# A graph network kernel: closing products, picks and word products in dealing changed

## Chip, cores and metric

One core of a Trainium2 chip runs the whole kernel. The metric is device time in microseconds. TensorE does the matrix products, VectorE, ScalarE and GpSimd the element-wise work, SyncE issues the DMAs.

## What is computed

```python
h = jnp.maximum(_layernorm(x), 0.0)
# block 1, over the edges (row, col) = (src, dst):
e = jnp.concatenate((h[row], h[col] - h[row]), axis=1)
m = batchnorm(jnp.einsum('ec,oc->eo', e, W))
x = x + jax.ops.segment_sum(m * jax.nn.sigmoid(m), row, num_segments=N)
# block 2, ten layers over the same edges:
H = jnp.maximum(_layernorm(x), 0.0)
Z = mix[0] * H
for l in range(1, 11):
    H = jax.ops.segment_sum(edge_weight[:, None] * H[src], dst, num_segments=N)
    Hn = jnp.linalg.norm(H, axis=1, keepdims=True)
    H = H / (Hn + EPS) * jnp.tanh(Hn + EPS)
    Z = Z + mix[l] * H
x = x + Z
```

N is 3125 nodes of 64 features, and there are 103125 edges, sorted by dst.

## The kernel before

Each engine has its own program, written out by hand, and runs it in order; semaphores alone tie the engines together. There are four stages.

**Tables.** Layernorm of x, the transposed edge list, the batch norm folded into the weights w_fold, and the node products p and q, for which a row of ones stands under the transposed features (h0t, row C, set on VectorE at L806). VectorE fills the tables of block numbers and of packed edge words (w_up, halves) meanwhile; L819 writes one of the halves.

**Dealing.** The edges lie in 806 columns of 128, in NG = 48 groups of G = 17 columns. Dealing sorts each group's edges by their source block of 128 nodes (NJ = 25 blocks), each edge to a slot given by its rank. For a group VectorE makes is_block, the one-hots of the blocks (L875). TensorE counts with it, by 17 products, how many edges of a block stand ahead of each edge (L1100, L1102). VectorE multiplies the counts with the one-hots (L881), reduces them to ranks (L891), and makes is_over, not_over (L901, L902) and rank_x (L904, semaphore rank_ready). Then the picks is_rank, one-hots of 128 ranks for each of the 17 columns: VectorE makes BY_DVE = 10 of them in two fives (rank_columns, L866) and ScalarE the other seven (L630, one each, and one L636 over all). GpSimd multiplies the two 32-bit words of each edge with not_over and is_over (L458, L460) and these with the block one-hots, for 25 blocks (L465, 850 elements) and for the next two (L468); semaphore values_ready. TensorE multiplies picks and words (L1114 and L1117, 17 products each: group_dealt), and ScalarE evicts the sums (L642, L645, L649: group_out). VectorE's loop runs over g = -2 to 47 and works on three groups at once: is_block of group g + 2, counts and ranks of g + 1, picks of g. TensorE's step i counts group i and then deals group i - 2. is_block has three buffers, the others two.

**Edges.** For each of the 25 source blocks the dealt edges are gone through in batches of up to four tiles of 128 edges, 325 batches in all. VectorE makes the picks of nodes (node_picks, L940), TensorE transposes them (L1137, L1138) and makes the pre-activations (L1144 to L1147), ScalarE evicts (L671) and applies silu (L676), VectorE multiplies the destination picks with the weights (L965), GpSimd splits the messages into halves (L584, L586), and TensorE adds the messages (L1166) and the adjacency (L1176) of the batch two before. The adjacency of a block is summed in PSUM in seven chunks of 512 destination nodes (the last of 53, which shares bank 7 with the message sums). A chunk's bank is opened by a product with zeros (L1174, for bank 7 L1163) and closed by another (L1180) after the last batch that touches it, which DONE_AT lists; then ScalarE and VectorE evict it (chunk_high L659, chunk_low L926) and it goes to HBM. The next source block's first batch waits at L1163 for the eviction of bank 7.

**Layers.** Ten layers of dense products with the adjacency, read from HBM (L1229).

Of the kernel before, what the change touches and what calls it, by code (L numbers as in the profile page):

```python
# [9 lines left out]
ALU = mybir.AluOpType  # L10
# [4 lines left out]
C = 64  # L15
P = 128
# [15 lines left out]
G = 17  # L32
# [86 lines left out]

BLOCKS = [-(-nd // P) for _, nd in CHUNKS]  # L120
# [26 lines left out]
BY_DVE = 10  # L147
# [3 lines left out]
def gnn_kernel(nc, x_d, src_d, dst_d, ew_d, w_d, gamma_d, beta_d, mean_d, var_d, mix_d, out_d):  # L151
# [10 lines left out]
    with ctx:  # L162
# [31 lines left out]
        def carve(shape, dt):  # L194
# [124 lines left out]
        blocks_ready, ahead_ready, ahead_used, rank_ready, pool_step = (  # L319
            sem(n) for n in ("blocks_ready", "ahead_ready", "ahead_used", "rank_ready", "pool_step"))  # L320
# [122 lines left out]
        def _(pool):  # L443
# [6 lines left out]

            for g in range(NG):
                b = g % 2
                own = words[:, g * G:(g + 1) * G, :]
                mine = slot_words[b][:, 0:2 * G * SLOTS].rearrange("p (k t s) -> p k t s", k=2, s=SLOTS)
                first = over_blocks(g)[0]
                n_over = min(2, NJ - first)
                pool.wait_ge(rank_ready, g + 1)
                nc.gpsimd.tensor_tensor(words_in[b], own, not_over[b].unsqueeze(2).to_broadcast([P, G, 2]), ALU.mult  # L458
                                        ).then_inc(pool_step, 1)
                nc.gpsimd.tensor_tensor(words_over[b], own, is_over[b].unsqueeze(2).to_broadcast([P, G, 2]), ALU.mult  # L460
                                        ).then_inc(pool_step, 1)
                pool.wait_ge(pool_step, 2 * (g + 1))
                if g >= 2:
                    pool.wait_ge(group_dealt, g - 1)
                nc.gpsimd.tensor_tensor(mine[:, :, :, 0:NJ], is_block[g % 3].unsqueeze(1).to_broadcast([P, 2, G, NJ]),  # L465
                                        words_in[b].rearrange("p t k -> p k t").unsqueeze(3).to_broadcast([P, 2, G, NJ]), ALU.mult
                                        ).then_inc(values_ready, 1)
                nc.gpsimd.tensor_tensor(mine[:, :, :, NJ:NJ + n_over],  # L468
                                        is_block[g % 3][:, :, first:first + n_over].unsqueeze(1).to_broadcast([P, 2, G, n_over]),
                                        words_over[b].rearrange("p t k -> p k t").unsqueeze(3).to_broadcast([P, 2, G, n_over]),  # L470
                                        ALU.mult).then_inc(values_ready, 1)
# [253 lines left out]
        def _(dve):  # L725
# [80 lines left out]
            nc.vector.memset(h0t[C:C + 1, :], 1.0)  # L806
# [56 lines left out]
            def rank_columns(g, t0, t1):  # L863

                for t in range(t0, t1):
                    last = nc.vector.scalar_tensor_tensor(out=is_rank[g % 2][:, t, :], in0=iota_h, scalar=rank_x[g % 2][:, t:t + 1],  # L866
                                                          in1=ones, op0=ALU.is_equal, op1=ALU.mult)
                last.then_inc(rank_dve_ready, 1)

            for g in range(-2, NG):  # L870
# [21 lines left out]
                if g >= 0:  # L892
                    rank_columns(g, BY_DVE // 2, BY_DVE)
                if 0 <= g1 < NG:
# [162 lines left out]
        def _(pe):  # L1057
# [24 lines left out]
            pe.wait_ge(w_folded, 3)  # L1082
# [70 lines left out]
            def add_batch(n):  # L1153
# [10 lines left out]
                for u, (g, _, _) in enumerate(tiles):  # L1164
                    edges = edge_src[n % DEEP][:, u, :]
                    last = nc.tensor.matmul(ps[7][:, 0:2 * C], edges, msg16[n % DEEP][:, u, :], start=False, stop=False)  # L1166
                    for c, col, w0, wide in window_pieces(g):
# [7 lines left out]
                        for h in range(2):  # L1175
                            last = nc.tensor.matmul(bank, edges, edge_dst[n % DEEP][:, u, w0:w0 + wide, 1 - h],  # L1176
                                                    start=False, stop=False)
                for _, c in DONE_AT.get(n, ()):
                    whole = ps[CHUNK_BANK[c % 3]][:, :] if c < NC - 1 else ps[7][:, 0:LAST_AT + TOP]
# [88 lines left out]
```

## Time and profile before

| | us |
|---|---|
| median of 3 runs (1698.56 to 1707.71) | 1699.05 |
| the profiled execution | 1696.59 |
| its span, first to last instruction | 1695.0 |
| TensorE busy | 1459.1 (86%) |
| VectorE busy | 1132.5 (67%) |
| ScalarE busy | 648.4 (38%) |
| GpSimd busy | 470.4 (28%) |

Tables run to 59.5 us, dealing to 347.1, a gap of stores and loads to 363.8, the edge stage to about 943, the layers to the end. In the rows below PE is TensorE, PEld its weight load, DVE VectorE, ACT ScalarE, POOL GpSimd. Consecutive instructions of an engine overlap in these rows: a matmul of 512 columns stands there with 377 ns, but the next starts about 215 ns after it. So costs on a busy engine are read from start to start.

### The profile page before, as it was taken

What the parts mean: (1) busy time and instruction counts of PE and PEld (TensorE: products, weight loads), DVE (VectorE), ACT (ScalarE), POOL (GpSimd) and SP (SyncE); (2) the same over time, 40 slices, a digit from 0 to 9 for tenths busy, and PEclk for the clock granted to TensorE, in tenths of its full rate; (3) what the DMA queues carried; (4) which work ended last, traced back from release to release, by engine and by line L of the source; (5) the groups of instructions that cost most, each with busy time, mean ns of one, the idle gap of its engine ahead of it and who ended that gap; (6) DMA issues with size and microseconds to landing.
All of it is one profiled execution on the core that took longest, in us unless ns stands there. A gap on an engine that the chain in (4) does not pass through costs nothing.

```text
span 1695.0 us, 47983 instructions
## 1 busy us (share of the span) xinstructions
PE 1459.1 (86%) x18794; PEld 1016.5 (60%) x18794; DVE 1132.5 (67%) x3247; ACT 648.4 (38%) x1678; POOL 470.4 (28%) x851
## 2 busy tenths in 40 slices
PE   3566666659999999999999588999999999999996
PEld 3455555549999889889999333444444444444442
DVE  7999999957777777777777534454553544544544
ACT  1455555536666666666666111111111111111111
POOL 0244444425565555555555100000000000000000
PEclk9789889979999999999999799999999999999998
DMA  2300000046555566555564699989989998898984
GB/s 52 78 14 3 4 4 3 4 159 236 214 212 210 199 231 237 218 205 204 205 236 156 249 425 422 352 332 350 341 321 351 338 347 329 340 347 333 355 328 165
DMA packets 84445, 385.95 MB, mean 228 GB/s; under 512 B 30651, under 2 KB 33930, under 8 KB 53258
## 3 DMA queue, kind: packets, MB, share of 16 engines
q1 hardware_dynamic: 84234, 383.15, 60.9%
q8 instruction: 131, 2.15, 0.5%
q14 instruction: 80, 0.66, 0.1%
HBM read 339.21 MB, written 43.91 MB: 226 GB/s over the span
## 4 chain that ended last, share of the span: by engine, by line
PE 67%; issue 10%; DMA 7%; POOL 7%; DVE 6%; ACT 1%; SPq 0%; POOLq 0%; DVEq 0%; ACTq 0%
PE bank L1229 34%; PE bank L1176 7%; DMA arena<-adjacency 6%; PE bank L1137 4%; POOL arena L465 4%; PE bank L1166 4%; PE bank L1138 3%; PE bank L1144 2%; PE bank L1146 2%; PE bank L1147 2%; PE bank L1145 2%; PE bank L1180 2%; PE bank L1174 2%; POOL arena L458 1%; POOL arena L468 1%
## 5 line engine op out<-in xcount | busy, mean ns | idle before, releaser
L1229 PE MATMUL bank<-arena,hh_all 128*128 128x512 f16 (+1 forms) x3500 | 685.3, 353 | 36.9 <-ACTq L685 20.0
L1229 PEld LDWEIGHTS bank<-arena,hh_all 128*128 128x128 f16 x3500 | 302.6, 98 | 391.4 <-DMA arena<-adjacency 29.6
L671 ACT ACTIVATE arena<-bank 128x512 f16<-128x512 f32 x325 | 191.2, 588 | 207.3 <-PE bank L1138 194.3
L1176 PE MATMUL bank<-arena 128*128 128x96 f16 (+15 forms) x2978 | 246.0, 200 | 1.0 <-issue 0.8
L965 DVE TENSOR_TENSOR arena<-bank,arena 128x384 f32<-128x384 f32 x325 | 177.4, 546 | 82.2 <-PE bank L1138 80.9
L1176 PEld LDWEIGHTS bank<-arena 128*128 128x128 f16 x2978 | 211.9, 97 | 18.3 <-issue 0.7
L586 POOL TENSOR_TENSOR arena<-arena 128x256 f16<-128x256 f32 x325 | 212.1, 652 | 25.9
L1166 PE MATMUL bank<-arena 128*128 128x128 f16 x1274 | 217.1, 218 | 0.9 <-POOL arena L586 0.9
L866 DVE SCALAR_TENSOR_TENSOR arena<-arena 128x128 f16<-128x128 f16 x480 | 204.1, 486 | 0.0
L1021 DVE TENSOR_REDUCE n_sq<-square 128x4 f32<-128x256 f32 (+1 forms) x70 | 27.3, 390 | 258.1 <-ACT square L705 256.6
L584 POOL CAST arena<-arena 128x256 f16<-128x256 f32 x325 | 127.8, 393 | 230.8 <-ACT arena L676 228.3
L1144 PE MATMUL bank<-arena 128*128 128x64 f16 x1274 | 184.8, 194 | 2.5 <-issue 1.4
L1146 PE MATMUL bank<-arena 96*128 96x64 f16 x1274 | 184.7, 193 | 0.8 <-issue 0.8
L1147 PE MATMUL bank<-arena 96*128 96x64 f16 x1274 | 184.6, 193 | 0.9 <-issue 0.9
L1145 PE MATMUL bank<-arena 128*128 128x64 f16 x1274 | 184.7, 193 | 0.4 <-issue 0.4
L940 DVE TENSOR_SCALAR arena<-arena 128x1024 f16<-128x1024 f16 x325 | 176.5, 543 | 9.5 <-DMA arena<-slot_rows 9.5
L1137 PE MATMUL bank<-arena 128*128 128x128 f16 x1274 | 169.3, 220 | 11.9 <-DVE arena L940 11.9
L1138 PE MATMUL bank<-arena 96*128 96x96 f16 x1274 | 166.2, 207 | 0.0
L630 ACT ACTIVATE arena<-arena 128x128 f16<-128x128 int16 x336 | 103.4, 388 | 128.8 <-DVE arena L904 128.8
L926 DVE SCALAR_TENSOR_TENSOR arena<-arena,bank 128x512 f16<-128x512 f16 (+1 forms) x175 | 107.9, 617 | 65.3 <-ACT arena L659 65.1
L705 ACT ACTIVATE square<-bank 128x256 f32<-128x256 f32 (+1 forms) x70 | 25.1, 359 | 288.9 <-PE bank L1199 288.9
L1138 PEld LDWEIGHTS bank<-arena 96*128 96x128 f16 x1274 | 124.6, 98 | 17.7
(182 smaller groups left out, 2438.4 us busy)
## 6 DMA issues: line engine op xcount, KB each, us to landing
arena<-adjacency SPq DMA_DIRECT2D x192, 1280.0 KB, 8.0
arena<-slot_rows SPq DMA_DIRECT2D x44, 1632.0 KB, 11.1
adjacency<-arena SPq DMA_DIRECT2D x25, 1536.0 KB, 5.9
arena<-slot_rows SPq DMA_DIRECT2D x4, 1600.0 KB, 9.3
arena<-slot_rows SPq DMA_DIRECT2D x2, 1664.0 KB, 9.6
slot_rows<-arena SPq DMA_DIRECT2D x74, 0.5 KB
arena<-q_halves SPq DMA_DIRECT2D x47, 24.0 KB
p_rows<-hh_all SPq DMA_DIRECT2D x1, 800.0 KB, 5.3
```

Source lines behind the costliest of these rows:

```text
L586: nc.gpsimd.tensor_tensor(msg16[n % DEEP][:, 0:nt, C:2 * C], whole_msg, msg16[n % DEEP][:, 0:nt, 0:C], ALU.subtract).then_inc(msg_ready, 1)
L671: nc.scalar.activation(edge_src[n % DEEP][:, 0:nt, :], ps[0][:, 0:nt * P].rearrange("p (t b) -> p t b", b=P), ACT.Copy).then_inc(src_out, 1)
L866: last = nc.vector.scalar_tensor_tensor(out=is_rank[g % 2][:, t, :], in0=iota_h, scalar=rank_x[g % 2][:, t:t + 1], in1=ones, op0=ALU.is_eq ...
L1137: nc.tensor.matmul(ps[0][:, u * P:(u + 1) * P], by_src[u], ident_h, start=True, stop=True)
L1138: last = nc.tensor.matmul(ps[2 + n % 2][:, u * W:(u + 1) * W], by_dst[u], ident_h[0:W, 0:W], start=True, stop=True)
L1144: nc.tensor.matmul(pre, by_src[u], p_block[:, a, 0:C], start=True, stop=False)
L1145: nc.tensor.matmul(pre, by_src[u], p_block[:, a, C:2 * C], start=False, stop=False)
L1146: nc.tensor.matmul(pre, by_dst[u], q_window[0:W, g, 0:C], start=False, stop=False)
L1147: last = nc.tensor.matmul(pre, by_dst[u], q_window[0:W, g, C:2 * C], start=False, stop=True)
L1166: last = nc.tensor.matmul(ps[7][:, 0:2 * C], edges, msg16[n % DEEP][:, u, :], start=False, stop=False)
L1176: last = nc.tensor.matmul(bank, edges, edge_dst[n % DEEP][:, u, w0:w0 + wide, 1 - h], start=False, stop=False)
L1229: last = nc.tensor.matmul(ps[ACC[c]][:, 0:nd], hh[r0 % 2][part][:, j, :], a[:, part, :], start=(j == 0 and part == 0), stop=(j == NJ - 1 a ...
```

## The change

Three things. The closing products with zeros are gone; the last real product into a chunk carries the stop flag (CLOSES lists them). VectorE's picks are a tensor-scalar comparison, without the multiplication by ones, and there are eight, so that ScalarE makes nine. The four products of words and one-hots move from GpSimd to VectorE (give_words), behind the second half of the picks and ahead of is_over; GpSimd sets h0t's row of ones in VectorE's place, and TensorE waits for a fourth count of w_folded.

```diff
+CLOSES = {(n, max(u for u, (g, _, _) in enumerate(BATCHES[n][1]) if any(p[0] == c for p in window_pieces(g))), c)
+          for n, done in DONE_AT.items() for _, c in done}
...
-BY_DVE = 10
+BY_DVE = 8
...
@@ GpSimd
-            for g in range(NG):
-                b = g % 2
...
-                pool.wait_ge(rank_ready, g + 1)
-                nc.gpsimd.tensor_tensor(words_in[b], own, not_over[b].unsqueeze(2).to_broadcast([P, G, 2]), ALU.mult
-                                        ).then_inc(pool_step, 1)
...
+            pool.wait_ge(iotas_ready, 5)
+            nc.gpsimd.memset(h0t[C:C + 1, :], 1.0).then_inc(w_folded, 1)
@@ VectorE
-            nc.vector.memset(h0t[C:C + 1, :], 1.0)
...
                 for t in range(t0, t1):
-                    last = nc.vector.scalar_tensor_tensor(out=is_rank[g % 2][:, t, :], in0=iota_h, scalar=rank_x[g % 2][:, t:t + 1],
-                                                          in1=ones, op0=ALU.is_equal, op1=ALU.mult)
+                    last = nc.vector.tensor_scalar(is_rank[g % 2][:, t, :], iota_h, rank_x[g % 2][:, t:t + 1], None, ALU.is_equal)
                 last.then_inc(rank_dve_ready, 1)
+
+            def give_words(g):
...
+                dve.wait_ge(rank_ready, g + 1)
+                nc.vector.tensor_tensor(words_in[b], own, not_over[b].unsqueeze(2).to_broadcast([P, G, 2]), ALU.mult
+                                        ).then_inc(words_ready, 1)
+                nc.vector.tensor_tensor(words_over[b], own, is_over[b].unsqueeze(2).to_broadcast([P, G, 2]), ALU.mult
+                                        ).then_inc(words_ready, 1)
+                dve.wait_ge(words_ready, 2 * (g + 1))
+                if g >= 2:
+                    dve.wait_ge(group_dealt, g - 1)
+                nc.vector.tensor_tensor(mine[:, :, :, 0:NJ], is_block[g % 3].unsqueeze(1).to_broadcast([P, 2, G, NJ]),
+                                        words_in[b].rearrange("p t k -> p k t").unsqueeze(3).to_broadcast([P, 2, G, NJ]), ALU.mult
+                                        ).then_inc(values_ready, 1)
+                nc.vector.tensor_tensor(mine[:, :, :, NJ:NJ + n_over],
...
                 if g >= 0:
                     rank_columns(g, BY_DVE // 2, BY_DVE)
+                    give_words(g)
@@ TensorE
-            pe.wait_ge(w_folded, 3)
+            pe.wait_ge(w_folded, 4)
...
                             last = nc.tensor.matmul(bank, edges, edge_dst[n % DEEP][:, u, w0:w0 + wide, 1 - h],
-                                                    start=False, stop=False)
-                for _, c in DONE_AT.get(n, ()):
-                    whole = ps[CHUNK_BANK[c % 3]][:, :] if c < NC - 1 else ps[7][:, 0:LAST_AT + TOP]
-                    last = nc.tensor.matmul(whole, zeros_h[:, 0:P], zeros_h[:, 0:CHUNK if c < NC - 1 else LAST_AT + TOP],
-                                            start=False, stop=True)
+                                                    start=False, stop=(h == 1 and (n, u, c) in CLOSES))
                 last.then_inc(batch_added, 1)
```

VectorE's queue in the steady part of dealing, one group before, with the semaphores that an instruction waits for:

```order
L875 TENSOR_TENSOR arena<-arena 128x425 [waits values_ready]
L881 TENSOR_TENSOR arena<-bank,arena 128x425 [waits blocks_ready,ahead_ready]
L866 SCALAR_TENSOR_TENSOR arena<-arena 128x128 [waits group_dealt,rank_ready]
L866 SCALAR_TENSOR_TENSOR arena<-arena 128x128 x4
L891 TENSOR_REDUCE arena<-arena 128x17 [waits ahead_used]
L866 SCALAR_TENSOR_TENSOR arena<-arena 128x128 x5
L901 TENSOR_SCALAR arena<-arena 128x17 [waits rank_act_ready,values_ready,dve_step]
L902 TENSOR_SCALAR arena<-arena 128x17
L904 SCALAR_TENSOR_TENSOR arena<-arena 128x17 [waits dve_step]
```

The same piece of VectorE's queue with the change, from the ahead product on; the lines have other numbers there, L849 is a pick, L861, L863, L868 and L871 are the products of words, L911 is rank_x:

```order
L887 TENSOR_TENSOR arena<-bank,arena 128x425 [waits blocks_ready,ahead_ready]
L849 TENSOR_SCALAR arena<-arena 128x128 [waits group_dealt,rank_ready]
L849 TENSOR_SCALAR arena<-arena 128x128 x3
L897 TENSOR_REDUCE arena<-arena 128x17 [waits ahead_used]
L849 TENSOR_SCALAR arena<-arena 128x128 x4
L861 TENSOR_TENSOR arena<-arena 128x34 [waits rank_ready]
L863 TENSOR_TENSOR arena<-arena 128x34
L868 TENSOR_TENSOR arena<-arena 128x34x25 [waits group_dealt,words_ready]
L871 TENSOR_TENSOR arena<-arena 128x34x2
L908 TENSOR_SCALAR arena<-arena 128x17 [waits rank_act_ready,values_ready,dve_step]
L909 TENSOR_SCALAR arena<-arena 128x17
L911 SCALAR_TENSOR_TENSOR arena<-arena 128x17 [waits dve_step]
```

The four word products stand ahead of L908, and with it ahead of rank_x.

TensorE's queue before, in the edge stage, where the first chunk of the first source block ends:

```order
L1166 MATMUL bank<-arena 128x128
L1176 MATMUL bank<-arena 128x49 x2
L1174 MATMUL bank<-arena 128x512
L1176 MATMUL bank<-arena 128x47 x2
L1180 MATMUL bank<-arena 128x512
L1137 MATMUL bank<-arena 128x128 [waits dst_ready,src_out,picks_ready]
```

The same place with the change (L1173 is the message product, L1183 the adjacency's, L1181 the opening one, L1144 the next batch's first):

```order
L1173 MATMUL bank<-arena 128x128
L1183 MATMUL bank<-arena 128x49 x2
L1181 MATMUL bank<-arena 128x512
L1183 MATMUL bank<-arena 128x47 x2
L1144 MATMUL bank<-arena 128x128 [waits dst_ready,src_out,picks_ready]
```

One product of 512 columns has left the queue, and nothing has come for it.

## Rows read from the trace of the kernel before

**Rows 1.** Busy time by stage: stretch, its us, each engine (instructions), PEclk, DMA, GB/s

```profile
59.50:347.10 287.60, 180.45 (x2414) 152.37 (x2414) 284.46 (x769) 164.96 (x551) 129.71 (x192) 0.89 0.06 14
...
363.80:943.00 579.20, 562.15 (x12246) 522.13 (x12246) 431.12 (x871) 365.78 (x824) 339.73 (x650) 0.99 0.57 207
```

**Rows 2.** In order of time, VectorE, a group: start us, us, line, operation

```profile
207.11 0.18 DVE L904 SCALAR_TENSOR_TENSOR arena<-arena 128x17 f32<-128x17 f32 x1
207.21 0.60 DVE L875 TENSOR_TENSOR arena<-arena 128x425 f16<-128x425 f32 x1
207.72 0.59 DVE L881 TENSOR_TENSOR arena<-bank,arena 128x425 f32<-128x425 f32 x1
208.23 2.87 DVE L866 SCALAR_TENSOR_TENSOR arena<-arena 128x128 f16<-128x128 f16 x5
211.02 0.58 DVE L891 TENSOR_REDUCE arena<-arena 128x17 f32<-128x425 f32 x1
211.53 1.39 DVE L866 SCALAR_TENSOR_TENSOR arena<-arena 128x128 f16<-128x128 f16 x5
212.84 0.16 DVE L901 TENSOR_SCALAR arena<-arena 128x17 f32<-128x17 f32 x1
...
213.03 0.18 DVE L904 SCALAR_TENSOR_TENSOR arena<-arena 128x17 f32<-128x17 f32 x1
```

**Rows 3.** In order of time, GpSimd in the same group

```profile
208.19 1.62 POOL L465 TENSOR_TENSOR arena<-arena 128x850 f32<-128x850 f16 x1
```

**Rows 4.** VectorE's groups by form, 363 to 372 us: shapes, count, busy us, mean ns, idle

```profile
L940 DVE TENSOR_SCALAR arena<-arena 128x1024 f16<-128x1024 f16 x4 | 1.9, 479 | 9.5 <-DMA arena<-slot_rows 9.5
...
L940 DVE TENSOR_SCALAR arena<-arena 128x512 f16<-128x512 f16 x1 | 0.3, 350 | 0.0
```

**Rows 5.** In order of time, VectorE in the tables

```profile
38.26 1.98 DVE L819 TENSOR_TENSOR arena<-arena 128x816 f16<-128x816 f32 x1
```

**Rows 6.** In order of time, ScalarE in the group of rows 2

```profile
207.32 2.15 ACT L630 ACTIVATE arena<-arena 128x128 f16<-128x128 int16 x7 [2.47 <-DVE arena L904]
209.51 0.95 ACT L636 ACTIVATE arena<-arena 128x896 f16<-128x896 f16 x1
...
210.56 0.26 ACT L649 ACTIVATE arena<-bank 54x128 f16<-54x128 f32 x1
```

**Rows 7.** In order of time, TensorE in the same group: dealing, then counting

```profile
207.09 0.92 PE L1114 MATMUL bank<-arena 128*128 128x54 f16 x17 [2.69 <-DVE arena L866]
...
209.98 1.88 PE L1102 MATMUL bank<-arena 128*128 128x400 f16 x16
```

**Rows 8.** Busy time and granted clock (third from the end) of that stretch

```profile
207.09:210.40 3.31, 3.31 (x37) 2.92 (x38) 3.31 (x7) 3.05 (x9) 2.72 (x4) 0.50 0.03 7
```

**Rows 9.** One line, L904: ns min/median/max, first and last start

```profile
L904 DVE SCALAR_TENSOR_TENSOR arena<-arena x48: 175/177/179, 65.1 to 342.7; 128x17 f32<-128x17 f32 x48
```

**Rows 10.** In order of time, VectorE and ScalarE in the tables

```profile
32.67 2.73 DVE L806 MEMSET arena<- 1x3200 f32 x1 [0.72 <-DVE arena L804]
...
48.11 1.54 ACT L619 ACTIVATE hh_all<-hh_all 128x1600 f16<-128x1600 f32 x1
...
53.18 1.82 DVE L848 SCALAR_TENSOR_TENSOR hh_all<-hh_all 128x1600 f16<-128x1600 f32 x1
```

**Rows 11.** One line, L1180: ns min/median/max, first and last start, forms

```profile
L1180 PE MATMUL bank<-arena x175: 238/377/382, 374.2 to 942.6; 128*128 128x512 f16 x150, 128*128 128x181 f16 x25
```

**Rows 12.** In order of time, TensorE: a closing product and two batches' first products

```profile
601.92 0.38 PE L1180 MATMUL bank<-arena 128*128 128x512 f16 x1
602.13 0.22 PE L1137 MATMUL bank<-arena 128*128 128x128 f16 x1
...
603.64 0.22 PE L1137 MATMUL bank<-arena 128*128 128x128 f16 x1
```

**Rows 13.** TensorE's waits, 380 to 920 us: in total, times, longest

```profile
PE bank L1163 <- ACT arena L671: 5.6, 16, 0.4
PE bank L1163 <- DVE z_acc L954: 1.8, 3, 0.7
```

More of the change, by code:

```diff
@@ L317, in gnn_kernel @@
         alone, moved = sem("alone"), sem("moved")
-        blocks_ready, ahead_ready, ahead_used, rank_ready, pool_step = (
-            sem(n) for n in ("blocks_ready", "ahead_ready", "ahead_used", "rank_ready", "pool_step"))
+        blocks_ready, ahead_ready, ahead_used, rank_ready, words_ready = (
+            sem(n) for n in ("blocks_ready", "ahead_ready", "ahead_used", "rank_ready", "words_ready"))
         values_ready, rank_dve_ready, rank_act_ready, group_dealt, group_out = (
@@ L448, in _ @@
             nc.gpsimd.iota(group_i[:, 0, :], pattern=[[STEP * SPELL - 1, NG // SPELL], [STEP, SPELL]], base=0, channel_multiplier=0).then_inc(iotas_ready, 1)
-            for g in range(NG):
-                b = g % 2
[L453 to L456, printed above, removed]
-                pool.wait_ge(rank_ready, g + 1)
-                nc.gpsimd.tensor_tensor(words_in[b], own, not_over[b].unsqueeze(2).to_broadcast([P, G, 2]), ALU.mult
-                                        ).then_inc(pool_step, 1)
[L460 to L471, printed above, removed]
+            pool.wait_ge(iotas_ready, 5)
+            nc.gpsimd.memset(h0t[C:C + 1, :], 1.0).then_inc(w_folded, 1)
             pool.wait_ge(pq_stored, 48)
@@ L865, in rank_columns @@
                 for t in range(t0, t1):
-                    last = nc.vector.scalar_tensor_tensor(out=is_rank[g % 2][:, t, :], in0=iota_h, scalar=rank_x[g % 2][:, t:t + 1],
-                                                          in1=ones, op0=ALU.is_equal, op1=ALU.mult)
+                    last = nc.vector.tensor_scalar(is_rank[g % 2][:, t, :], iota_h, rank_x[g % 2][:, t:t + 1], None, ALU.is_equal)
                 last.then_inc(rank_dve_ready, 1)
+            def give_words(g):
+                b = g % 2
+                own = words[:, g * G:(g + 1) * G, :]
+                mine = slot_words[b][:, 0:2 * G * SLOTS].rearrange("p (k t s) -> p k t s", k=2, s=SLOTS)
+                first = over_blocks(g)[0]
+                n_over = min(2, NJ - first)
+                dve.wait_ge(rank_ready, g + 1)
[10 more added lines that the diff above has]
+                nc.vector.tensor_tensor(mine[:, :, :, NJ:NJ + n_over],
+                                        is_block[g % 3][:, :, first:first + n_over].unsqueeze(1).to_broadcast([P, 2, G, n_over]),
+                                        words_over[b].rearrange("p t k -> p k t").unsqueeze(3).to_broadcast([P, 2, G, n_over]),
+                                        ALU.mult).then_inc(values_ready, 1)
             for g in range(-2, NG):
```

## The prediction

> **What bounds the kernel now.** I read the busy time and the granted clock stage by stage, then one group of dealing and one batch of the edge stage in order of time. The reader should see that two stages have different limits. In dealing (59.5 to 347.1 us) VectorE is busy 284.46 us of 287.60 and TensorE 180.45 [rows 1]: VectorE sets the pace. In the edge stage (363.8 to 943.0) TensorE is busy 562.15 us of 579.20 while VectorE has 431.12, ScalarE 365.78 and GpSimd 339.73 [rows 1]: TensorE sets the pace, at a granted clock of 0.99. The layers behind it and the 16.7 us of stores and loads between the two stages are not touched and only start earlier.
>
> One group of dealing takes VectorE 5.92 us (from the L904 at 207.11 to the next at 213.03), without a gap [rows 2]. Its ten picks on L866 come in two fives. The second five take 1.31 us to the start of what follows (211.53 to 212.84), 0.26 each. The first five take 2.79 us (208.23 to 211.02), and exactly then GpSimd's large product L465 runs, 1.62 us [rows 3]. One pick stands still behind that product, so GpSimd's work costs VectorE 1.48 us in each group although VectorE waits for none of its results.
>
> **Dealing, VectorE's new group.** Costs are from start to start, since a row's duration overlaps the next start by about 0.08 us.
> - Kept: is_block L875 0.51, ahead product L881 0.51, reduction L891 0.51, is_over and not_over 0.19 and the dependent rank_x 0.10 [rows 2]. Sum 1.82 us.
> - Eight picks in place of ten, as a tensor-scalar of 128 half-precision elements with a pointer. The same form stands on L940: 479 ns for 1024 elements and 350 ns for 512 [rows 4], that is 0.25 ns an element and a fixed 0.22. For 128 elements I get 0.25 long, 0.17 from start to start. Eight cost 1.36 us. The other end is that they keep L866's undisturbed 0.26: 2.08 us.
> - The word products. Two small ones of 34 elements: 0.10 each, and the second has to finish before the large one starts, 0.20 + 0.05 for a wait of two semaphores; together 0.38 with rounding up. The large one has 850 elements: L875 shows that a broadcast product with mixed types goes at (0.60 - 0.18)/(425 - 17) = 1.03 ns an element against L904 [rows 2], so 0.51 + 425 x 1.03 = 0.95 us. The one of 68 elements is 0.14. Sum 1.47 us. The trace has one row that speaks for a dearer product: L819, 816 elements with half-precision elements four apart, took 1.98 us [rows 5], 2.4 ns an element. I take the cheap price, since the new operands run over neighbouring elements as L875's do, and keep L819's as the upper end (another 1.1 us).
>
> The new group is 1.82 + 1.36 + 1.47 = 4.65 us if nothing else is later. The 1.48 us of stalls are gone with GpSimd's products; GpSimd has nothing left to do in this stage.
>
> **What is late next in dealing.** ScalarE gets nine picks for seven. Its seven take 2.19 us to the start of L636 (207.32 to 209.51), 0.29 for each one more; L636 grows from 896 to 1152 elements, at most 0.27 us on its 0.95; from its start to the end of the evictions, L649's, it is 1.31 us now [rows 6]. That is 2.77 + 1.31 + 0.27 = 4.35 us, and it starts when L904's result is there. So ScalarE fits into 4.65 us with 0.3 to spare and is the floor of any further gain. Its picks are ready 2.80 + 1.22 = 4.0 us after L904's end, the word products 4.3 us after it, so TensorE's dealing of a group now starts on VectorE's word products, no longer on its picks. In the stretch granted half the clock, 1.2 GHz, TensorE needs 4.8 us for a dealing and the counting behind it (207.09 to 211.86) [rows 7, 8]. Its counting result is due at VectorE's L881 two groups later, 9.7 us after L904; 4.3 + 4.8 = 9.1, so even the slow stretch leaves 0.6 us. That cover would fail if TensorE stayed at 1.2 GHz, where 4.8 is above 4.65: it would cost 0.1 us in each group.
>
> The new waits of VectorE in dealing stand in front of the word products: for rank_ready (its own, long past), for its own small products (counted) and for group_dealt of two groups before, some 5 us past. Behind them on VectorE are is_over and rank_x, on which ScalarE waits; that is in the 4.65.
>
> Of 48 groups 46 go at the steady pace (48 times L904 from 65.1 to 342.7 us [rows 9]; the last interval is a short one, of 5.4). They save 46 x 1.27 = 58.4 us. The group ahead of the last, without L875, saves the same 1.3; the last is then set by ScalarE (4.2 us in place of 4.4) and saves 0.2. **Dealing: 59.9 us.**
>
> **The memset of h0t.** On VectorE L806 holds 2.73 us [rows 10]. VectorE has no idle time from there to 57 us that another engine sets: the q16 rows it needs at L848 (53.18) were there at 49.65 (L619's end) [rows 10], 3.5 us early, and they come earlier too, since TensorE's products wait for the folded weights behind L806. On GpSimd the memset follows the iotas in the first microseconds and may take ten times as long unseen. The fourth count of w_folded adds nothing. **2.7 us.**
>
> **The closing products.** There are 175 on L1180, 150 of 512 columns and 25 of 181 [rows 11]. One of 512 holds TensorE 0.21 us (601.92 to 602.13) [rows 12]; one of 181 is 0.14 us shorter by its duration (the 238 and the 377 ns in [rows 11]), 0.08. Sum 150 x 0.215 + 25 x 0.08 = 34.2 us. The flag on the last real product costs nothing: it adds no instruction. Is all of it on the path? TensorE's whole waiting for ScalarE and VectorE at L1163 is 7.4 us in this stage [rows 13], at the change from one source block to the next. The batch from 602.13 to 603.64 has no closing product at all and runs in 1.51 us without waiting [rows 12], so the other engines already keep up with what the changed batches become. On the average VectorE needs 431 us of a stage that shrinks to 545. The bounds are 0 (every closed sum is waited for by its evictions, which then set the pace) and 34.2; I take 34.2, since the eviction of a closed chunk is two batches ahead of the bank's next use. **34.2 us.**
>
> **Sum.** 59.9 + 2.7 + 34.2 = 96.8 us. The profiled execution took 1696.59 us (1.6 of it outside its span of 1695.0) and becomes 1599.8. The median shown is 1699.05, 2.5 above it, pulled by a third value of 1707.71; I put the new time between the two readings of it (1599.8 and 1602.3), at **1601**.
>
> **Rivals.**
> 1. *ScalarE becomes the bound.* If picks or products are cheaper than my rows, VectorE falls below 4.35 us and ScalarE, whose nine picks and larger L636 come each group, sets about 4.38: 46 x 0.28 = 13 us more, 1588. Against it: L940's fixed part already gives 0.17 for a pick.
> The Trainium skill (VectorE: DVE Perf Modes, on the TRN2 errata) prices a VectorE instruction at 58 cycles and its elements over the mode's rate, 0.09 us for a pick in the four-wide mode; by it VectorE would need 4.0 us and this rival would be the result. By that rule the old pick would take 0.19 us; the undisturbed ones stand 0.26 apart [rows 2], so this trace does not bear it out for this form.
> 2. *The picks are not faster in the new form* (0.26 each): 8 x 0.09 = 0.72 us a group, 34 us, 1635. Against it L940; for it that L940 is eight times as long.
> 3. *The word products go at L819's pace:* 1.1 us a group, 51 us, 1652.
> 4. *The edge stage gives part back:* the evictions or the message chain turn up in place of the closing products. Half to all of 34 us: 1618 to 1635. For it: the 7.4 us of waits show that the chain at a block's end is already longer than its cover. Against it: the batch without a closing product.
> 5. *TensorE's order bites in dealing:* its dealing starts later in the group, and counting is late whenever the clock is down. 0.1 to 0.3 us a group: 1606 to 1615.
> 6. *Slower than before.* One mechanism: VectorE's 850-element product, whose output rows have gaps and whose two inputs are both broadcast, runs at several cycles an element. The other gains are worth 96/47 = 2.05 us a group, so from 3.0 us for that product (3.5 ns an element, nearly twice GpSimd's 1.62 us) the change loses. At 3.5 us it would be 47 x 2.55 = 120 us, 1721. No row of this trace is near that.
>
> **How the numbers follow.** My forecast (with rival 5's lower part), 1592 to 1611: 0.60. Rival 1: 0.07. Rival 2: 0.08. Rival 3: 0.06. Rival 4: 0.12. Rest of 5: 0.05. Rival 6: 0.02. The range 1587 to 1632 holds the forecast, rival 1, rival 5 and most of rival 4 and cuts through rival 2; it leaves out rivals 3 and 6. A measurement of this kernel can tell about 0.5% from no change, 8.5 us. All cases but the last are further below than that: faster 0.97, same 0.01, slower 0.02.
>
> **What would show it.** Between two rank_x on VectorE 4.6 to 4.7 us; picks some 0.25 us long and none held up; the large word product 1.0 us long; ScalarE idle 0.2 to 0.4 us in each group, waiting on rank_x; TensorE's first dealing product released by VectorE's word products. VectorE's memset row gone and the first is_block near 56.8. The edge stage 545 us long at the full granted clock, with still some 7 us of waits at the opening product of each block; if they grow by 10 or more, rival 4 holds. I am wrong at the picks if they are 0.34 long, at the products if that row is near 2 us, and at the order if VectorE waits at the ahead product.

## The result: 62 us faster, not 100

The changed kernel takes 1638.77 us (median of 4, 1636.4 to 1645.8) against 1701.07 before (median of 4): ratio 0.9635, 95% interval 0.9593 to 0.9677. The forecast was 1601, with a range of 1587 to 1632. It is faster, as forecast, but the time is 7 us above the range's upper end.

The profiled execution is the slowest of the four, 1645.8 us with a span of 1644.1. Busy time by stage, in the columns of [rows 1] (dealing, edge stage, layers):

```profile
56.20:280.10 223.90, 156.33 (x2425) 132.38 (x2426) 218.61 (x867) 203.17 (x647) 0.00 (x0) 0.99 0.08 18
296.68:865.70 569.02, 535.13 (x12071) 510.81 (x12071) 426.62 (x871) 366.44 (x824) 340.68 (x650) 0.98 0.58 211
885.70:1644.10 758.40, 701.68 (x4000) 322.74 (x4000) 344.77 (x1470) 103.35 (x280) 0.00 (x0) 0.97 0.86 329
```

And the layers of the kernel before:

```profile
963.00:1695.00 732.00, 692.44 (x4000) 320.98 (x4000) 344.47 (x1470) 103.39 (x280) 0.00 (x0) 0.99 0.90 340
```

| stretch | before | after | difference | forecast |
|---|---|---|---|---|
| start to the first is_block | 59.5 | 56.2 | -3.3 | -2.7 |
| to the first node pick of the edge stage | 304.3 | 240.5 | -63.8 | -59.9 |
| to TensorE's first product of the layers | 599.2 | 589.0 | -10.2 | -34.2 |
| layers, to the end | 732.0 | 758.4 | +26.4 | 0 |

Tables and dealing gave a little more than forecast. The edge stage gave less than a third of its term. And the layers, which the prediction set aside as "not touched", lost 26 us with the same 4000 products.

**Dealing.** One group of the changed kernel on VectorE in order of time:

```profile
203.16 0.18 DVE L911 SCALAR_TENSOR_TENSOR arena<-arena 128x17 f32<-128x17 f32 x1
203.25 0.60 DVE L881 TENSOR_TENSOR arena<-arena 128x425 f16<-128x425 f32 x1
203.76 0.59 DVE L887 TENSOR_TENSOR arena<-bank,arena 128x425 f32<-128x425 f32 x1
204.27 0.73 DVE L849 TENSOR_SCALAR arena<-arena 128x128 f16<-128x128 f16 x4
204.92 0.59 DVE L897 TENSOR_REDUCE arena<-arena 128x17 f32<-128x425 f32 x1
205.43 0.73 DVE L849 TENSOR_SCALAR arena<-arena 128x128 f16<-128x128 f16 x4
206.07 0.18 DVE L861 TENSOR_TENSOR arena<-arena 128x34 f32<-128x34 f32 x1
206.18 0.18 DVE L863 TENSOR_TENSOR arena<-arena 128x34 f32<-128x34 f32 x1
206.40 1.04 DVE L868 TENSOR_TENSOR arena<-arena 128x850 f32<-128x850 f16 x1
207.36 0.23 DVE L871 TENSOR_TENSOR arena<-arena 128x68 f32<-128x68 f16 x1
207.50 0.17 DVE L908 TENSOR_SCALAR arena<-arena 128x17 f32<-128x17 f32 x1
...
207.70 0.18 DVE L911 SCALAR_TENSOR_TENSOR arena<-arena 128x17 f32<-128x17 f32 x1
```

It answers to [rows 2]: 4.54 us in place of 5.92. A pick stands 0.16 us from the next (204.27 to 204.92 for four), the large word product 0.96. ScalarE and TensorE in the same group:

```profile
203.37 2.74 ACT L614 ACTIVATE arena<-arena 128x128 f16<-128x128 int16 x9 [0.25 <-DVE arena L911]
```

```profile
203.11 0.63 PE L1121 MATMUL bank<-arena 128*128 128x54 f16 x17 [1.31 <-DVE arena L871]
```

ScalarE is idle for 0.25 us and waits for rank_x; TensorE's dealing is released by VectorE's last word product. All intervals between two L911 behind the first are 4.54 or 4.55 us, up to the last one of 4.03.

**The edge stage.** What TensorE waits for in the changed kernel, 320 to 855 us (total us, times, longest), to set beside [rows 13]:

```profile
PE bank L1170 <- DVE z_acc L961: 9.4, 16, 1.0
PE bank L1152 <- issue: 3.9, 3, 2.0
PE bank L1145 <- issue: 3.5, 3, 1.2
PE bank L1144 <- issue: 3.2, 3, 1.6
PE bank L1183 <- issue: 3.2, 3, 1.7
PE bank L1153 <- issue: 2.0, 2, 1.8
...
PE bank L1170 <- DVE arena L972: 1.1, 1, 1.1
...
PE bank L1170 <- ACT arena L655: 0.7, 2, 0.3
PE bank L1170 <- POOL arena L570: 0.7, 2, 0.3
```

Two things have grown. The waits at each block's opening product L1170 are 11.9 us against 7.4. And the waits put down to "issue", where no semaphore holds TensorE, are 18.4 us in all (with three smaller rows of 1.1, 0.8 and 0.7), against 5.5 in the same stretch of the kernel before.

**The layers.** TensorE in order of time where its loop jumps back, in the changed kernel:

```profile
1183.01 0.82 PE L1232 MATMUL bank<-arena,hh_all 128*128 128x53 f16 x24
1187.82 1.46 PE L1232 MATMUL bank<-arena,hh_all 128*128 128x512 f16 x3 [3.99 <-DVE turn_lo L999]
1190.56 1.01 PE L1232 MATMUL bank<-arena,hh_all 128*128 128x512 f16 x2 [1.28 <-issue]
```

and at such a jump in the kernel before:

```profile
1261.04 5.17 PE L1229 MATMUL bank<-arena,hh_all 128*128 128x53 f16 x43
```

Before, the products run on through the jump. Now TensorE stands still for 4.0 us, makes three products and stands still for 1.3 us. The loop runs four times, with three jumps back; the stalls of 4.0 to 5.9 us are at 1183.8, 1331.3 and 1478.4. The record of the jump itself, an instruction of TensorE's sequencer (PEldq), shows it most directly. It has four executions, the last of which does not jump; after the name come the shortest, the median and the longest in ns, before and after:

```profile
L1242 PEldq COMPARE_BRANCH  x4: 76/210/231, 1261.3 to 1678.5; - x4
```

```profile
L1245 PEldq COMPARE_BRANCH  x4: 76/4230/6069, 1183.3 to 1627.3; - x4
```

A jump that took 0.21 to 0.23 us takes 4.2 to 6.1. The granted clock follows: it is full ahead of the stall, half behind it, and full again 10 us later:

```profile
1176.00:1184.00 8.00, 7.12 (x87) 4.03 (x83) 5.55 (x22) 1.99 (x5) 0.00 (x0) 1.00 0.92 352
1185.20:1195.30 10.10, 6.20 (x15) 2.09 (x16) 3.24 (x15) 0.73 (x3) 0.00 (x0) 0.50 0.13 28
1196.00:1206.00 10.00, 10.00 (x49) 4.40 (x48) 3.37 (x20) 1.27 (x4) 0.00 (x0) 1.00 0.84 322
```

The page's row on the queue that brings instructions tells where to look. Before, and after:

```profile
q8 instruction: 131, 2.15, 0.5%
```

```profile
q8 instruction: 157, 2.57, 0.6%
```

One packet is 2.15 MB / 131 = 16.4 KB. The changed kernel has 350 TensorE instructions fewer (175 products, each with its weight load) and fetches 26 packets more. The Trainium skill (Runtime: NRT & Kernel Launch, Instruction fetch mechanics) says that an engine's instructions come in blocks of 16 KiB, which are 256 instructions, that TensorE's memory holds 128 KiB of them, which is eight blocks, that the next block is fetched while the current one runs, and that a taken branch to a block outside those held waits until it is fetched. The packets agree in size.

They agree in number too. TensorE has 38567 records in the trace before and 38217 after, and 3 x 1635 of each are repeats of the loop. What is left fills 131.5 and 130.1 blocks. So the kernel before fetched each block once, and the changed one fetched 27 of its 157 again: nine at each of the three jumps.

From this comes theory A. In the compiled program TensorE's layer loop has 1635 instructions, 6.4 blocks. The blocks' borders were found by numbering TensorE's records in the trace in order of time: all eighteen such gaps of 0.5 us or more in the edge stage of the changed kernel lie at number 193 modulo 256. By that numbering the loop began 87 instructions into a block before and touched seven blocks. Taking out 350 instructions moves its start to 249 into a block, 7 ahead of the border, and it touches eight. With the block fetched ahead that is one more than the eight that fit, so the first blocks would be gone at every jump.

### The profile page after: what moved, and what is told of

It is laid out like the page before. It is cut to its first block, busy times and chain, and to the rows that moved or that the text cites. A ratio compares the mean times of both kernels' runs of the same rounds, so it can differ in the third digit from the quotient of the medians.

```text
span 1644.1 us, 47633 instructions
## 1 busy us (share of the span) xinstructions
PE 1411.1 (86%) x18619; PEld 981.1 (60%) x18619; DVE 1058.1 (64%) x3342; ACT 687.2 (42%) x1774; POOL 344.4 (21%) x660
## 4 chain that ended last, share of the span: by engine, by line
PE 68%; ACT 12%; DVE 9%; DMA 7%; issue 4%; POOL 0%; SPq 0%; DVEq 0%; POOLq 0%; ACTq 0%
PE bank L1232 37%; ACT arena L614 7%; PE bank L1183 7%; DMA arena<-adjacency 6%; PE bank L1144 4%; PE bank L1173 4%; ACT arena L620 3%; PE bank L1145 3%; PE bank L1154 2%; PE bank L1151 2%; PE bank L1153 2%; PE bank L1152 2%; PE bank L1181 2%; DMA arena<-slot_rows 1%; DVE arena L871 1%
## 5 line engine op out<-in xcount | busy, mean ns | idle before, releaser
L1232 PE MATMUL bank<-arena,hh_all 128*128 128x512 f16 (+1 forms) x3500 | 694.6, 356 | 53.8 <-ACTq L669 20.0
L1232 PEld LDWEIGHTS bank<-arena,hh_all 128*128 128x128 f16 x3500 | 304.3, 99 | 415.6 <-issue 39.5
L1183 PE MATMUL bank<-arena 128*128 128x96 f16 (+15 forms) x2978 | 248.6, 201 | 4.0 <-issue 4.0
L1183 PEld LDWEIGHTS bank<-arena 128*128 128x128 f16 x2978 | 213.5, 97 | 23.1 <-issue 5.4
L1173 PE MATMUL bank<-arena 128*128 128x128 f16 x1274 | 219.0, 219 | 1.7 <-POOL arena L570 0.9
L1144 PE MATMUL bank<-arena 128*128 128x128 f16 x1274 | 171.0, 221 | 15.9 <-DVE arena L947 12.6
L947 DVE TENSOR_SCALAR arena<-arena 128x1024 f16<-128x1024 f16 x325 | 173.0, 532 | 11.0 <-DMA arena<-slot_rows 11.0
L614 ACT ACTIVATE arena<-arena 128x128 f16<-128x128 int16 x432 | 131.4, 388 | 31.6 <-DVE arena L911 31.6
L1144 PEld LDWEIGHTS bank<-arena 128*128 128x128 f16 x1274 | 123.6, 98 | 16.9 <-issue 16.5
```

The costliest lines, as they stand in the source:

```text
L614: last = nc.scalar.activation(apart[:, t - BY_DVE, :], iota16, ACT.Abs, bias=rank_x[g % 2][:, t:t + 1], scale=-1.0)
L1144: nc.tensor.matmul(ps[0][:, u * P:(u + 1) * P], by_src[u], ident_h, start=True, stop=True)
L1232: last = nc.tensor.matmul(ps[ACC[c]][:, 0:nd], hh[r0 % 2][part][:, j, :], a[:, part, :], start=(j == 0 and part == 0), stop=(j == NJ - 1 a ...
```

## The experiments

All runs are set against the kernel before on the same chip. "Edge" is from TensorE's first to its last product of the stage, "layers" from its first product to the end, both from each run's profiled execution.

| kernel | median us | ratio (interval) | edge | layers |
|---|---|---|---|---|
| changed kernel | 1638.8 | 0.9635 (0.9593 to 0.9677) | 568.4 | 758.3 |
| closing products alone removed | 1708.2 | 1.0039 (1.0025 to 1.0053) | 566.1 | 759.1 |
| dealing alone changed | 1631.9 | 0.9596 (0.9580 to 0.9612) | 580.7 | 731.9 |
| changed, 12 waits ahead of the layers | 1613.5 | 0.9489 (0.9464 to 0.9514) | 563.4 | 733.5 |
| changed, 4 waits ahead of the layers | 1643.8 | 0.9670 (0.9653 to 0.9687) | 564.0 | 759.9 |
| before, 100 waits ahead of the layers | 1719.9 | 1.0135 (1.0097 to 1.0172) | 580.5 | 751.0 |
| changed, closing products of 16 columns | 1616.7 | 0.9511 (0.9494 to 0.9528) | 558.5 | 734.8 |
| changed, 65 waits ahead of the edges | 1613.5 | 0.9480 (0.9457 to 0.9503) | 562.3 | 733.6 |
| changed, 129 waits ahead of the edges | 1613.3 | 0.9484 (0.9467 to 0.9501) | 559.1 | 733.5 |
| scalar picks alone | 1655.1 | 0.9731 (0.9704 to 0.9757) | 582.1 | 733.4 |
| products on VectorE alone | 1696.8 | 0.9975 (0.9962 to 0.9988) | 581.1 | 734.4 |
| dealing changed, two closing products | 1668.8 | 0.9806 (0.9779 to 0.9833) | 607.3 | 742.4 |
| changed, 12 waits, seven picks | 1614.1 | 0.9504 (0.9476 to 0.9532) | 559.9 | 733.5 |

**The two parts apart.** The first kernel is the one before without closing products; the second is the changed one with them.

```diff
 # closing products alone removed, from the kernel before
-                                                    start=False, stop=False)
-                for _, c in DONE_AT.get(n, ()):
...
+                                                    start=False, stop=(h == 1 and (n, u, c) in CLOSES))
```

> The kernel before with the closing products alone removed (the stop flag on the last real product), dealing as it was. My prediction's term would give 34 us less than before, about 1665. Theory A, from the trace of the changed kernel: 350 fewer TensorE instructions (a weight load and a product each) move the start of TensorE's layer loop to 8 instructions ahead of the end of a block of 256 instructions, so that the loop's 1635 instructions touch eight blocks in place of seven; each of the three jumps back then stalls TensorE by 4 to 6 us twice and the granted clock falls to half for 7 to 10 us. By it the layers take 758 us in place of 732, the edge stage some 590 in place of 599, and the whole is slower than before: about 1715. Theory B (what is slow is tied to the moved dealing: transfers or caches that meet at another time): layers stay at 732.

```diff
 # dealing alone changed, from the changed kernel
-                                                    start=False, stop=(h == 1 and (n, u, c) in CLOSES))
+                                                    start=False, stop=False)
+                for _, c in DONE_AT.get(n, ()):
...
```

> The changed kernel with the closing products put back: only dealing and the memset are changed. If removing them is worth 34 us in the changed kernel this is 34 us slower than it, 1673. Theory A: TensorE's loop starts where it did, layers 732 us, edge stage 599, dealing 67 us shorter, so 1634: faster than the changed kernel although it does 175 products more. Theory B: layers near 758.

Taking away 175 products makes the kernel before slower, 1708 against 1701, with dealing as it was: theory A's sign, though 7 us under its figure. Of these the edge stage explains half: it gave 12.5 us (578.6 to 566.1) where 9 were expected. Putting them back makes the changed kernel faster, 1632 against 1639. The layers follow the closing products (759 without, 732 with) and not dealing. Theory B falls.

**The loop's place.** Twelve and four wait instructions on a value that is long there, where TensorE is idle for 20 us between the edges and the layers. (Pairs of waits go into one instruction, so the code has 26 and 10 calls.)

```diff
+            for _ in range(26):
+                pe.wait_ge(batch_added, NB)
             pe.sem_inc(unit_used, RING)
```

> The changed kernel with 12 more wait instructions on TensorE, on a semaphore value that is long there, ahead of the layers, where TensorE is idle for 20 us anyway. Theory A: the loop's start moves from 8 instructions ahead of a block's end to some 4 behind it; it touches seven blocks; the three stalls and clock drops go: layers 732 to 736 us, whole about 1615. Theory B: as the changed kernel, 1639.

> The same with 4 wait instructions in place of 12. Theory A: the loop's start still lies in the old block, eight blocks: 1639 as the changed kernel, 23 us slower than with 12. If the extra waits themselves helped (TensorE or another engine gets time), 4 would give a third of the gain, 1631. Theory B: 1639 for both.

Eight wait instructions decide 30 us: 1613.5 with twelve, 1643.8 with four. The waits of TensorE from 1050 to 1560 us, with twelve and with four:

```profile
PE bank L1202 <- DVE turn_lo L999: 4.9, 7, 0.7
PE bank L1234 <- DMA arena<-adjacency: 2.9, 5, 1.2
```

```profile
PE bank L1234 <- issue: 11.7, 4, 4.8
PE bank L1234 <- DVE turn_lo L999: 8.9, 2, 4.6
PE bank L1202 <- DVE turn_lo L999: 4.9, 7, 0.7
...
```

The row with 8.9 us is of the same kind as the one with "issue": both hold stalls at the jump, whose own record takes 4.4 to 4.9 us with four waits and 0.21 to 0.23 with twelve. The page counts 130 packets of instructions with twelve waits:

```profile
q8 instruction: 130, 2.13, 0.5%
```

and 157 with four, as in the changed kernel. The twelve-wait kernel is 25 us faster than the changed one and beats both kernels of this study.

The same shift was then made in the kernel before, which needs nothing else to become slow:

```diff
+            for _ in range(202):
+                pe.wait_ge(batch_added, NB)
             pe.sem_inc(unit_used, RING)
```

> The kernel before with 100 more wait instructions (on a value long there) on TensorE ahead of the layers, where it is idle for 20 us. Nothing else changes. Theory A (the layer loop's place in blocks of 256 instructions): the loop's start moves from 87 to 187 instructions into its block, so that its 1635 instructions touch eight blocks in place of seven; layers 758 in place of 732, 157 packets of instructions in place of 131, whole about 1727 against 1701. Theory B (the place plays no part): 1701 to 1703.

1719.9 against 1700.2: the cause is the place, not what was removed. It is 7 us less than expected, and the trace says why: here only the second and third of the three jumps stalled, for 5.4 and 5.5 us. The packets agree: 150, where its instructions fill 131.9 blocks, so 18 were fetched again, nine for each stalled jump. Why the first jump did not stall was not found.

```profile
PE bank L1231 <- DVEq L1045: 5.5, 1, 5.5
PE bank L1231 <- issue: 5.4, 1, 5.4
```

Over all kernels of this study the loop starts 5, 58, 87 or 122 instructions into a block and runs free, or 187, 249 or 253 and stalls (187 at two jumps of three). A loop of 1635 instructions begins to touch an eighth block from 158 on (7 x 256 - 1635 = 157).

**The edge stage.** Its "issue" waits lie at borders of blocks. Theory S says that the closing products had given TensorE's instructions time to arrive, theory P that the instruction which falls on the border decides. Short closing products keep every instruction's place and take the time away; waits ahead of the stage move all places. Two closing products give more time.

```diff
 # closing products of 16 columns, from the changed kernel
+                for _, c in DONE_AT.get(n, ()):
+                    whole = ps[CHUNK_BANK[c % 3]][:, 0:16] if c < NC - 1 else ps[7][:, 0:16]
+                    last = nc.tensor.matmul(whole, zeros_h[:, 0:P], zeros_h[:, 0:16],
+                                            start=False, stop=True)
```

> The changed kernel with closing products of 16 columns in place of 512, so TensorE has as many instructions as before, each at the same place in its block, but without their time (150 x 0.19 us less). Layers: loop where it was, 732. Edge stage: theory S (TensorE, without the long products, runs through its instructions faster than blocks of them arrive, wherever the border falls): some 18 us of stalls at block borders as in the changed kernel, edge stage about 568. Theory P (which instruction falls on the border decides): 7 us of stalls as in the kernel before, edge stage about 555. Whole: S 1619, P 1606.

```diff
 # 65 and 129 wait instructions, from the changed kernel
+            for _ in range(130):   # 258
+                pe.wait_ge(group_out, NG)
             pe.wait_ge(zeros_ready, 1)
```

> The changed kernel with 65 wait instructions on TensorE ahead of the edge stage (idle there for 12 us). The layer loop then starts 58 instructions into a block: seven blocks, layers 732. In the edge stage every border lies 65 instructions earlier in the code. Theory S: again 15 to 20 us of stalls, whole 1613. Theory P: the stalls change with the place, 5 to 20 us, whole 1600 to 1615.

> The same with 129 wait instructions: loop start 122 into a block, layers 732. Theory S: stalls of 15 to 20 us as with 65, whole 1613. Theory P: another sum than with 65, by more than 4 us.

```diff
 # two closing products; 162 wait instructions ahead of the layers
                 for _, c in DONE_AT.get(n, ()):
...
+                    nc.tensor.matmul(whole, zeros_h[:, 0:P], zeros_h[:, 0:CHUNK if c < NC - 1 else LAST_AT + TOP],
+                                     start=False, stop=False)
                     last = nc.tensor.matmul(whole, zeros_h[:, 0:P], zeros_h[:, 0:CHUNK if c < NC - 1 else LAST_AT + TOP],
                                             start=False, stop=True)
```

> Changed dealing, with two closing products for each chunk in place of none, and waits ahead of the layers that put the loop back to its old place in its block. Against the version with one closing product (1632 us): 175 products more are 34 us of TensorE's time. Theory S (long products give the blocks of instructions time to arrive): the stalls at block borders fall from 8 us to 0 to 4 and the waits at the opening product too, whole 1656 to 1660. If stalls have nothing to do with long products: 1666 and more.

The stalls at block borders over the stage, in us: the sum of the gaps of more than 0.3 us between TensorE's records at numbers 193 to 196 modulo 256, one figure for each run's profile:

```
two closing products                           2.4
one (before; before with 100 waits;
  scalar picks; products; dealing alone)       6.3    7.8    9.2    7.5    7.7
one of 16 columns                             12.3
none (changed; 4 waits; 12 waits; closing
  products alone removed; seven picks)        19.2   19.2   19.2   19.2   15.2
none, borders moved by 65 and by 129          16.0   15.5
```

Each long product that goes adds to the stalls. Moving the borders by 65 or 129 instructions changes them by no more than they differ at one place (19.2 and 15.2; the waits ahead of the layers do not move the borders of the edge stage). That is theory S in the main. The short products are not quite the same as none: their 12.3 us lie 3 below the lowest figure without any, and their edge stage, 558.5 us, lies nearer to what theory P gave (555) than to theory S (568). This remainder was not taken apart.

The whole with two closing products, 1668.8 us, missed the 1656 to 1660 expected by theory S and lies where its rival was expected. The stages tell why. The edge stage is 26.6 us longer than with one closing product (607.3 and 580.7), not 34, and the stalls fell to 2.4, as theory S says. Another 14 us came behind it: the longer row of waits ahead of the layers took 3 us more, and the layers took 742 us in that profile, with jumps of 0.23 us or less but more waiting for the adjacency's transfers (24.8 us beyond the first wait, 17.2 with dealing alone changed). Why the transfers were later was not found. TensorE's waits from 320 to 855 us there:

```profile
PE bank L1170 <- ACT arena L655: 3.6, 12, 0.4
...
PE bank L1170 <- DVE z_acc L961: 0.6, 1, 0.6
```

The waits at L1170 go the same way: 4.2 us with two, 7.5 with one, 11.5 with none (twelve waits ahead of the layers). So part of the closing products' time was time in which TensorE would have waited anyway.

**Dealing, taken apart.** Scalar picks alone in the kernel before, and word products on VectorE alone with ten picks in the old form:

```diff
 # scalar picks alone
-                    last = nc.vector.scalar_tensor_tensor(out=is_rank[g % 2][:, t, :], in0=iota_h, scalar=rank_x[g % 2][:, t:t + 1],
-                                                          in1=ones, op0=ALU.is_equal, op1=ALU.mult)
+                    last = nc.vector.tensor_scalar(is_rank[g % 2][:, t, :], iota_h, rank_x[g % 2][:, t:t + 1], None, ALU.is_equal)
 # products on VectorE alone, from the changed kernel with closing products
-BY_DVE = 8
+BY_DVE = 10
... and the two lines above the other way round
```

> The kernel before with the scalar form of the picks alone: ten on VectorE, seven on ScalarE, products of words on GpSimd, closing products kept. By my prices a pick falls from 0.26 to 0.16 us and one pick in each group still stands still behind GpSimd's large product (1.48 us): a group of dealing 5.92 - 10 x 0.10 = 4.9 us, 46 us less in all, 1655. Rival: the scalar form and GpSimd stand in each other's way more often (the ranks come earlier, GpSimd's other products block picks too): 5.4 us a group, 1676.

> The kernel before with the products of words on VectorE and the memset on GpSimd, but ten picks in the old form and the closing products kept. The stall of 1.48 us a group goes and the products come (1.38 us as the changed kernel's trace shows): 5.8 us a group, with the memset 3 us, whole 1692. Rival: the stall was not GpSimd's product (a pick would still be held up): 7.2 us a group, 1765.

The scalar form alone takes 1655.1, as expected. In order of time on VectorE:

```profile
205.48 2.43 DVE L866 TENSOR_SCALAR arena<-arena 128x128 f16<-128x128 f16 x5
207.83 0.58 DVE L890 TENSOR_REDUCE arena<-arena 128x17 f32<-128x425 f32 x1
208.33 0.89 DVE L866 TENSOR_SCALAR arena<-arena 128x128 f16<-128x128 f16 x5
209.14 0.16 DVE L900 TENSOR_SCALAR arena<-arena 128x17 f32<-128x17 f32 x1
```

The first five, beside GpSimd's product, take 2.35 us to the next start and the second five 0.81: the stall is there in the scalar form too, 1.54 us. With the products on VectorE and the old picks no five is held up:

```profile
204.53 1.39 DVE L849 SCALAR_TENSOR_TENSOR arena<-arena 128x128 f16<-128x128 f16 x5
205.84 0.59 DVE L898 TENSOR_REDUCE arena<-arena 128x17 f32<-128x425 f32 x1
206.35 1.39 DVE L849 SCALAR_TENSOR_TENSOR arena<-arena 128x128 f16<-128x128 f16 x5
207.66 0.19 DVE L862 TENSOR_TENSOR arena<-arena 128x34 f32<-128x34 f32 x1
```

Both take 1.31 us. But the products cost VectorE nearly what the stall had: a group takes 5.87 us, and the whole is 4 us faster with the memset's 3 in it. So of dealing's 67 us some 46 are the scalar form's, about 4 the products' and the memset's together, and of the remaining 17 us most comes with the two picks fewer (0.32 us a group, 15 us over 47 groups, an estimate; there is no run with ten scalar picks and the products on VectorE).

**How much room ScalarE has left.**

```diff
 # from the version with twelve waits
-BY_DVE = 8
+BY_DVE = 7
```

> The changed kernel with 12 waits ahead of the layers (1613 us), and seven picks on VectorE with ten on ScalarE in place of eight and nine. VectorE's group falls from 4.54 to 4.38 us; ScalarE's sum (ten picks 3.06, from the comparison with 1280 elements to the last eviction 1.4) is 4.5 us and starts on VectorE's rank. If that sum is right ScalarE sets the pace at 4.5 to 4.6 us and the time stays within 3 us of 1613. If ScalarE had room to spare: 4.38 us a group, 1606.

1614.1, the same as with eight. ScalarE in order of time:

```profile
203.03 3.03 ACT L614 ACTIVATE arena<-arena 128x128 f16<-128x128 int16 x10
206.10 1.27 ACT L620 ACTIVATE arena<-arena 128x1280 f16<-128x1280 f16 x1
...
207.62 2.74 ACT L614 ACTIVATE arena<-arena 128x128 f16<-128x128 int16 x9
```

(The view ends inside the last row, so it counts nine of the ten.) It has no idle time left and takes 4.59 us (203.03 to 207.62): ScalarE sets the pace. Eight and nine is the balance.

## Why the prediction was wrong, point by point

- **What bounds each stage:** right for dealing and, by its busy share, for the edge stage.
- **The stall of a pick behind GpSimd's product:** right. It is gone where the products are VectorE's, and stays where only the picks' form changes.
- **VectorE's new group:** forecast 4.65 us, measured 4.54. The picks were 0.01 us each too dear, the small word products 0.05. The large product came at 0.96 (forecast 0.95); rivals 2, 3 and 6 did not happen.
- **What is late next in dealing:** right. ScalarE waits 0.25 us a group, TensorE's dealing starts on the word products, and VectorE waits at the ahead product only at the start (3.5 us in two waits; 3.0 in one before). Rivals 1 and 5 did not happen.
- **The memset:** 3.3 us for 2.7; 0.7 us of idle time in front of it went too.
- **The closing products:** here the first step failed. "One holds TensorE 0.21 us" was right, "all of it is on the path" was not. In like profiles (580.7 with them, 563.4 without) their removal gave 17.3 us of 34.2: some 11 us went into stalls at borders of blocks of instructions (7.7 to 19.2) and 4 into the waits at the opening product (7.5 to 11.5). The changed kernel's own edge stage is 568.4, another 5 us over the version with twelve waits; its stalls are the same, and its granted clock over the stage is 0.98 to 0.99. How far the clock explains the 5 us is not shown. The batch without a closing product that I took as proof stood between batches that had one and could not show this. The "issue" waits of 5.5 us were in the trace before and were not looked at. Rival 4 named the size, half or more of the gain back, but for the evictions and the message chain alone, and its sign was 10 us more at the opening product: there were 4.5.
- **"The layers are not touched and only start earlier":** this step failed, and it is the largest single miss: +26.4 us where nothing was put (the edge stage missed its term by 24.0). The layers' code is untouched, but its loop begins at another place in a block of TensorE's instructions (249 in place of 87), so that TensorE stalled at each of the three jumps back. The rivals held nothing of the kind. With the loop put back by twelve waits the kernel takes 1613.5 us, inside the range; the rest to 1601 is the edge stage's shortfall, less the 4 us that dealing gave above its term.

## What to carry to other kernels

A change that adds or removes instructions ahead of a long loop moves the loop's start within a block of its engine's instructions. Count the blocks of 256 instructions that the loop touches from where it starts, and compare the packets of the instruction queue before and after; where they rise, a few waits in an idle stretch ahead of the loop can win the time back (here 25 us). In a stage that streams unrolled code, a dispensable long product is not worth its full time, since instructions and evictions arrive under it: price its removal with the stage's "issue" waits in view. And price a GpSimd instruction by what it holds up on VectorE as well as by its own time.

## What I had not expected of the hardware

- TensorE's loop of 1635 instructions fetched nothing again when it touched seven blocks. When it touched eight it fetched nine blocks again at each jump and stalled, but for the first jump of one kernel. Over three jumps the cost was 26 us, of which the stalls themselves are 18.1 (14.1 at the jumps and 4.0 just behind them). The granted clock was 0.50 for 7 to 10 us behind each; outside its stalls TensorE worked for some 18 us at half speed, so I estimate 9 us as what the clock cost.
- In the edge stage's straight code, whose products take 0.04 us each on average, TensorE stood still for 0.5 to 2.1 us at 14 to 18 of some 97 borders of blocks without closing products, at 7 to 9 with one for each chunk, and at two with two.
- A pick of 128 half-precision elements takes 0.16 us from start to start in the scalar form and 0.26 with a second input tensor, and either form is held up for the whole of GpSimd's 1.6 us product.
- The memset of one partition of 3200 elements costs GpSimd what it cost VectorE, about 2.8 us.
